# A five-stage attention chain: identity matrix on its own semaphore, four staging buffers for the first stage's weights, the next stage's weights split over groups 1 to 5

### What does this kernel compute?

```python
# x: (128, 64, 160), ctx: (128, 64, 256), all float32
x = _L0_xattn_ref(x, ctx, Wq, Wk, Wv, Wk_ip, Wv_ip, Wo, bo)
#   q = split_heads(x @ Wq.T, 20)        heads of 8
#   k, v = split_heads(ctx @ Wk.T, 20), split_heads(ctx @ Wv.T, 20)
#   out = softmax(q k^T / sqrt(8)) v;  x = out @ Wo.T + bo + x
#   (the reference's second key/value pair takes tokens past the 77th: there are none)
x = _L1_xattn_ref(x, ctx, ...)
#   n = layer_norm(x); x = x + attention(n, n)       20 heads of 64
#   n = layer_norm(x); x = x + attention(n, ctx)     20 heads of 64
#   x = geglu_ff(layer_norm(x)) + x
```

### What does the change do?

The identity is loaded first, on a semaphore `eye_in` of its own, and TensorE's first transpose waits for that one; the wait for the other plain loads moves to TensorE's first values projection and, on GpSimd, behind the first two `context_lo`; VectorE's falls away. The context is requested before x. The stage's own weights get four staging buffers. The 24 pieces of the next stage are split one after each step of groups 1 to 5, and the programs of ScalarE and VectorE are unrolled over groups 0 to 5.

```diff
-def over_groups(engine, body):
-    body(0, True, False, True)
-    body(1, True, True, True)
-    with engine.Fori(2, GROUPS - 1) as g:
+def over_groups(engine, body, unrolled=2):
+    for g in range(unrolled):
+        body(g, True, g > 0, True)
+    with engine.Fori(unrolled, GROUPS - 1) as g:
         body(g, True, True, True)
...
-    def __init__(self, nc, ctx, tag, loads, jobs):
+    def __init__(self, nc, ctx, tag, loads, jobs, depth=2, times=TIMES):
...
     def load(self, act, n):
         if n < len(self.jobs):
             source, hi, lo = self.jobs[n]
-            if n >= 2:
-                act.wait_ge(self.loads.split, self.first + n - 1)
-            act.dma_start(self.stage[n % 2][:, 0:source.shape[1]], source).then_inc(self.loads.staged[n % 2], 16)
+            if n >= self.depth:
+                act.wait_ge(self.loads.split, self.first + n - self.depth + 1)
+            act.dma_start(self.stage[n % self.depth][:, 0:source.shape[1]], source)\
+               .then_inc(self.loads.staged[n % self.depth], 16)
 
     def round_hi(self, act, n):
         if n == 0:
-            self.load(act, 0)
-        self.load(act, n + 1)
+            for first in range(self.depth - 1):
+                self.load(act, first)
+        self.load(act, n + self.depth - 1)
...
-        plain = [(identity[:], eye), (mask_sb[:], mask), (ln.bias[:], row(bo)),
+        plain = [(mask_sb[:], mask), (ln.bias[:], row(bo)),
...
-        own = Splitter(nc, ctx, tag + "_own", loads, weights.jobs)
-        splitter = Splitter(nc, ctx, tag, loads, following.jobs)
+        own = Splitter(nc, ctx, tag + "_own", loads, weights.jobs, depth=4)
+        splitter = Splitter(nc, ctx, tag, loads, following.jobs, times=[(g, s) for g in range(1, 6) for s in range(units)])
...
             def load(g):
                 if real(g - 1):
+                    sp.wait_ge(c_turned, 2 * g)
+                sp.dma_start(c_x[:], ctx_in[g]).then_inc(c_arrived, 16)
+                if real(g - 1):
                     sp.wait_ge(spread, 2 * g)
                 sp.dma_start(x[:], x_in[g]).then_inc(arrived, 16)
-                if real(g - 1):
-                    sp.wait_ge(c_turned, 2 * g)
-                sp.dma_start(c_x[:], ctx_in[g]).then_inc(c_arrived, 16)
 
             def body(g, front, tail, ahead):
                 if isinstance(g, int) and g == 0:
+                    sp.dma_start(identity[:], eye).then_inc(eye_in, 16)
                     load(0)
...
# GpSimd
-            pool.wait_ge(loads.loaded, loaded)
...
                     context_lo(0, 0)
                     context_lo(0, 1)
+                    pool.wait_ge(loads.loaded, loaded)
                     diagonal_keys(0, 0)
...
# ScalarE (VectorE likewise, with rest_lo)
-                    for half in (2 * s, 2 * s + 1):
-                        splitter.at(g, half, lambda n: splitter.round_hi(act, n))
+                    splitter.at(g, s, lambda n: splitter.round_hi(act, n))
-            over_groups(act, body)
+            over_groups(act, body, unrolled=6)
...
# VectorE
-            dve.wait_ge(loads.loaded, loaded)
...
# TensorE, first transposes of the context
-                    pe.wait_ge(loads.loaded, loaded)
+                    pe.wait_ge(eye_in, 16)
...
             def project_values(g, tp):
                 pe.wait_ge(k_in[1] if tp else q_in[1], g + 1)
+                if g == 0 and tp == 0:
+                    pe.wait_ge(loads.loaded, loaded)
```

More of the change, by code:

```diff
@@ L92, in __init__ @@
     def __init__(self, nc):
-        self.staged = [nc.alloc_semaphore(f"w_staged{i}") for i in range(2)]
+        self.staged = [nc.alloc_semaphore(f"w_staged{i}") for i in range(4)]
         self.rounded = nc.alloc_semaphore("w_rounded")
@@ L96, in __init__ @@
         self.loaded = nc.alloc_semaphore("w_loaded")
-        self.arrivals, self.jobs, self.plain = [0, 0], 0, 0
+        self.arrivals, self.jobs, self.plain = [0] * 4, 0, 0
     def plain_loads(self, sp, tiles):
@@ L130 @@
     TIMES = [(0, s) for s in range(4, UNITS)] + [(g, s) for g in (1, GROUPS - 1) for s in range(UNITS)]
-    def __init__(self, nc, ctx, tag, loads, jobs):
-        self.loads, self.jobs, self.first = loads, jobs, loads.jobs
-        self.stage = [ctx.enter_context(nc.sbuf_tensor(f"{tag}_stage{i}", [P, PIECE], F32)) for i in range(2)]
+    def __init__(self, nc, ctx, tag, loads, jobs, depth=2, times=TIMES):
+        self.loads, self.jobs, self.first, self.depth, self.times = loads, jobs, loads.jobs, depth, times
+        self.stage = [ctx.enter_context(nc.sbuf_tensor(f"{tag}_stage{i}", [P, PIECE], F32)) for i in range(depth)]
         self.arrived = []
         for n in range(len(jobs)):
-            loads.arrivals[n % 2] += 16
-            self.arrived.append(loads.arrivals[n % 2])
+            loads.arrivals[n % depth] += 16
+            self.arrived.append(loads.arrivals[n % depth])
         loads.jobs += len(jobs)
-        assert len(jobs) < len(self.TIMES)
+        assert len(jobs) < len(times)
     def load(self, act, n):
@@ L144, in load @@
             source, hi, lo = self.jobs[n]
-            if n >= 2:
-                act.wait_ge(self.loads.split, self.first + n - 1)
-            act.dma_start(self.stage[n % 2][:, 0:source.shape[1]], source).then_inc(self.loads.staged[n % 2], 16)
+            if n >= self.depth:
+                act.wait_ge(self.loads.split, self.first + n - self.depth + 1)
+            act.dma_start(self.stage[n % self.depth][:, 0:source.shape[1]], source)\
+               .then_inc(self.loads.staged[n % self.depth], 16)
     def round_hi(self, act, n):
         if n == 0:
-            self.load(act, 0)
-        self.load(act, n + 1)
+            for first in range(self.depth - 1):
+                self.load(act, first)
+        self.load(act, n + self.depth - 1)
         source, hi, lo = self.jobs[n]
-        act.wait_ge(self.loads.staged[n % 2], self.arrived[n])
-        act.activation(hi, self.stage[n % 2][:, 0:source.shape[1]], ACT.Copy).then_inc(self.loads.rounded, 1)
+        act.wait_ge(self.loads.staged[n % self.depth], self.arrived[n])
+        act.activation(hi, self.stage[n % self.depth][:, 0:source.shape[1]], ACT.Copy).then_inc(self.loads.rounded, 1)
     def rest_lo(self, dve, n):
         source, hi, lo = self.jobs[n]
-        stage, w = self.stage[n % 2], source.shape[1]
+        stage, w = self.stage[n % self.depth], source.shape[1]
         dve.wait_ge(self.loads.rounded, self.first + n + 1)
@@ L169, in at @@
     def at(self, body, step, split, behind=0):
-        if isinstance(body, int) and (body, step) in self.TIMES:
-            n = self.TIMES.index((body, step)) - behind
+        if isinstance(body, int) and (body, step) in self.times:
+            n = self.times.index((body, step)) - behind
             if 0 <= n < len(self.jobs):
@@ L1016, in ip_attention @@
         last_total = sb("last_total", [P, 2, 2, 4])
+        eye_in = sem("eye_in")
         arrived, c_arrived = sem("arrived"), sem("c_arrived")
@@ L1344, in body @@
                             ln.normalise(dve, GROUPS, t)
-                    for half in (2 * s, 2 * s + 1):
-                        splitter.at(g, half, lambda n: splitter.rest_lo(dve, n), behind=1)
-            over_groups(dve, body)
+                    splitter.at(g, s, lambda n: splitter.rest_lo(dve, n), behind=1)
+            over_groups(dve, body, unrolled=6)
         @block.tensor
```

### Where does the old version spend its time?

How to read it: one execution, slowest core, us unless ns; L and a number is a source line. 1 busy time by engine, 2 the same in 40 slices (tenths; PEclk the granted TensorE clock), 3 DMA queues, 4 the chain that set the end, 5 groups by cost and what they waited for, 6 DMA issues and landing times. The chain is left out here.

```text
span 2937.5 us, 93804 instructions
## 1 busy us (share of the span) xinstructions
PE 2757.3 (94%) x39168; PEld 2292.7 (78%) x39168; DVE 1521.5 (52%) x2929; ACT 1533.1 (52%) x2798; POOL 855.2 (29%) x744
## 2 busy tenths in 40 slices
PE   6788988799999999999999999999999999998999
PEld 4566766678888888788877888888888888887888
DVE  4666766755454445444554444444444444444554
ACT  4555555455556556555664555555555555553222
POOL 2333333322232223222331222222222222223343
PEclk7899998889999999999999999999999999999999
DMA  2121121121000000000012000000000100001221
GB/s 75 46 59 43 43 60 46 40 56 31 24 20 15 15 24 20 15 15 24 16 31 70 24 30 22 23 22 22 22 22 22 31 22 22 22 16 47 59 63 50
DMA packets 132912, 97.99 MB, mean 33 GB/s; under 512 B 5088, under 2 KB 132576, under 8 KB 132576
## 3 DMA queue, kind: packets, MB, share of 16 engines
q1 hardware_dynamic: 123936, 82.97, 9.8%
q10 hardware_dynamic: 8640, 9.70, 1.2%
HBM read 71.69 MB, written 20.97 MB: 32 GB/s over the span
## 5 line engine op out<-in xcount | busy, mean ns | idle before, releaser
L269 POOL TENSOR_TENSOR cross_sm_prob<-cross_sm_e,cross_sm_inverse 128x512 f32<-128x512 f32 x160 | 167.2, 1045 | 832.1 <-DVE cross_sm_inverse L249 825.0
L269 POOL TENSOR_TENSOR self_sm_prob<-self_sm_e,self_sm_inverse 128x512 f32<-128x512 f32 x160 | 167.3, 1046 | 671.4 <-DVE self_sm_inverse L249 671.4
L241 DVE TENSOR_REDUCE cross_sm_total<-cross_sm_e 128x8 f32<-128x512 f32 x160 | 109.3, 683 | 193.1 <-ACT cross_sm_e L253 193.1
L747 PEld LDWEIGHTS self_sm_y<-self_wo,self_outs 128*128 128x128 f32 x1280 | 182.3, 192 | 6.7 <-issue 1.4
L747 PE MATMUL self_sm_y<-self_wo,self_outs 128*128 128x160 f32 x1280 | 186.5, 302 | 1.0 <-DVE ln_xo L450 1.0
L227 DVE TENSOR_REDUCE cross_sm_top<-cross_sm_scores 128x8 f32<-128x512 f32 x160 | 110.4, 690 | 147.9 <-PE cross_sm_scores L715 144.3
L747 PEld LDWEIGHTS cross_sm_y<-cross_wo,cross_outs 128*128 128x128 f32 x1280 | 180.3, 190 | 7.0 <-issue 1.4
L747 PE MATMUL cross_sm_y<-cross_wo,cross_outs 128*128 128x160 f32 x1280 | 184.6, 300 | 1.1 <-DVE ln_xo L450 1.0
L583 ACT ACTIVATE cross_outs<-cross_sm_out 128x512 f32<-128x512 f32 x160 | 95.7, 598 | 159.4 <-PE cross_sm_out L735 159.4
L583 ACT ACTIVATE self_outs<-self_sm_out 128x512 f32<-128x512 f32 x160 | 95.6, 598 | 158.1 <-PE self_sm_out L735 158.0
L566 ACT ACTIVATE cross_keys<-cross_sm_proj 128x512 f32<-128x512 f32 x160 | 95.6, 598 | 157.0 <-PE cross_sm_proj L683 156.9
(11 more groups left out here) (202 smaller groups left out, 7640.6 us busy)
## 6 DMA issues: line engine op xcount, KB each, us to landing
x<-ln_xo SPq DMA_DIRECT2D x48, 320.0 KB, 2.5
ln_x<-x SPq DMA_DIRECT2D x48, 320.0 KB, 2.9
ln_xr<-x SPq DMA_DIRECT2D x48, 320.0 KB, 3.1
ip_c_x<-in_ctx SPq DMA_DIRECT2D x16, 512.0 KB, 5.5
cross_c_x<-in_ctx SPq DMA_DIRECT2D x16, 512.0 KB, 4.0
ip_x<-in_x SPq DMA_DIRECT2D x16, 320.0 KB, 4.1
ln_xr<-in_x SPq DMA_DIRECT2D x16, 320.0 KB, 3.7
out<-ln_xo SPq DMA_DIRECT2D x16, 320.0 KB, 2.4
```

The costliest lines, as they stand in the source:

```text
L241: dve.tensor_reduce(self.total[:, u % 2, :, :], self.e[u % 2][:], axis=AX.X, op=ALU.add)\
L269: pool.tensor_tensor(self.prob[r][:], self.e[r][:], self.inverse[:, r, :, :].unsqueeze(3).broadcast_to([P, 2, 4, 64]), ALU.mult).then_inc( ...
L747: last = pe.matmul(sm.y[:, 0:DIM], outs[:, 2 * w + z, block], wo_sb[:, u, :], start=u == 0, stop=u == UNITS - 1)
```

### What were the times without the change?

| what | value |
|---|---|
| median of 3 runs | 2943.84 us |
| profiled execution, its own time | 2939.34 us |
| its span | 2937.5 us |
| granted TensorE clock, mean over the span | 0.973 |
| PE busy | 2757.3 us (94%) |
| PE weight loads busy | 2292.7 us (78%) |
| DVE busy | 1521.5 us (52%) |
| ACT busy | 1533.1 us (52%) |
| POOL busy | 855.2 us (29%) |

### What did the forecast say?

No engine is full in the first stage; the round from scores through VectorE, ScalarE and transposes binds its steps. 2943.8 - 5.5 (start) - 16 (splits) = 2922 us, stated as 2924 since clock and phase may give some back; range 2908 to 2940.

### Faster or slower?

Change in run time: +0.45%.

The changed kernel takes 2955.56 us (median of 6 runs, 2954.89 to 2958.46) against 2943.57 us for the kernel before in its 6 runs: the ratio is 1.0045, with a 95% interval of 1.0032 to 1.0057. It is 12 us slower. The profiled execution took 2958.46 us, with a span of 2956.7 us, against 2939.34 us and 2937.5 us before; so the two traces lie 19 us apart. The granted TensorE clock is 0.973 in both. The engines do the same work: PE 2758.2 us busy, DVE 1520.2 us, ACT 1531.9 us, POOL 854.8 us.

A forecast was written before the change was run, and what follows sets the result against it.

The forecast's parts named there:

- The start: First stage's opening: transposes at about 6 us, first projection at about 13 instead of 18.9; 5 to 6 us less, on the path.
- The splits: First stage's pieces for the next stage: one a step costs 0.7 us each, 17 in all, instead of about 33; gain some 16.
- the cost of a pair: Two pieces in one step: the second waits for a transfer only just asked for, 4.04 us in the row shown.
- The other side: Strongest contrary case, first stage: pieces cost 1.65 us anywhere, 40 us; four more unrolled bodies stall some 10 us; 2955 us.

### Why was the prediction wrong?

The prediction was 2924 us, 20 us less than before; the kernel takes 2955.56 us, 12 us more (ratio 1.0045, interval 1.0032 to 1.0057).

**The main cause of the measured outcome: the context is requested ahead of x at every group.** The prediction read this swap as a matter of the start, "with the identity and the context first", and gave the other 15 groups no term. That is the step that failed. SyncE sends its requests in a burst when a group's result can be stored, in step 4; ScalarE's next step copies x, in order, ahead of that step's second copy for the transposes and of the next exponential. With the 512 KB of the context ahead of it, x lands 5.8 us after its request instead of 4.2, and the request is itself 0.55 us later. ScalarE stood 69.8 us before these copies instead of 41.1. With the swap alone in the kernel before, the kernel took 2971.45 us for 2943.95 (ratio 1.0108, interval 1.0062 to 1.0153), and with the order put back in the changed kernel it took 2930.8 us for 2955.6: 25 to 28 us, either way. In the eight groups that split nothing, a group takes 35.0 to 35.1 us in the two kernels with the context first and 31.1 to 33.1 us in the six with x first. This wait was in the trace of before, 41.1 us in all, the third-largest idle time of ScalarE in the stage, and no term of the sum came from it. With x moved ahead of one more request, the second load of x for the residual sum (`ln_xr`), the kernel before took 2931.25 us for 2945.56.

**The start** was to save 5.5 us. The transposes began at 6.18 us instead of 10.20, as estimated, but the first projection at 15.11 us instead of the estimated 13 (18.91 before), so that the first exponential came 4.5 us earlier. The projection waited for the last own pieces all the same: ScalarE rounded them at 12.42 us, in order behind its copies of the context and of x, and VectorE subtracted them after that. With the start alone changed the kernel took 2942.6 us for 2943.95, a ratio of 0.9997 with an interval of 0.9973 to 1.0021: a gain at the end is not shown, and one of 4 us is not excluded.

**The splits** were to save 16 us, with a price of 0.7 us a piece instead of 1.4. The old price was about right: with the splitting alone moved, groups 0, 1, 14 and 15 got 29.5 us shorter for 19 pieces less, 1.6 each. The new one was too low. That kernel took 2935.5 us for 2943.95 (ratio 0.9975, interval 0.9956 to 0.9995), 8.5 us less, and some 20 pieces in groups 2 to 5 cost 25 us, 1.25 each. The prediction had named the transfer that lands too late as the cost of a pair, and that wait did go; but a request of piece n+1 needs the buffer of piece n-1, which VectorE subtracts only at the end of the same step, so that ScalarE now waited for VectorE instead: in the changed kernel it stood 32.2 us before its 24 pieces, 29.6 of them for VectorE, after 36.5 us with the pairs. A third buffer, added to the changed kernel with x first, took those waits down to 2.5 us and the median from 2930.8 to 2910.45 us (the two profiled executions lie 7.9 us apart); it puts groups 2 to 5 at 140.4 us for 132.3 without pieces, 0.4 us a piece. With that buffer the estimate of 0.7 us would have been on the safe side for these groups.

**The sum** of the parts measured one at a time is 27.5 - 1.3 - 8.5 = +17.7 us, against +12 measured together; the 6 us between lie within the intervals of the parts.

**The other side** that the prediction named came out at 2955 us, nearly the measured time, from pieces at 1.65 us each wherever they stand and a 10 us stall of the four more unrolled bodies. The runs don't bear that out: the kernel with the new splitting and the unrolling, and nothing else changed, is 8.5 us faster than before, and with a third buffer pieces and unrolling together lengthen groups 2 to 5 by 8 us. No run has the unrolling alone. The number met the result by chance.

### What carries over to other kernels?

When a diff swaps two requests "for the start", read the swap in every iteration: list what one queue sends in a burst, and put first what the next step of an in-order engine needs, here x before the context and ahead even of the second load of x for the residual sum, which alone gave 14 us. Look too at what the burst itself waits for: here x's buffer was free some 25 us before the request, which stood behind the wait for a store; what moving it would give is untested. And when a wait for a transfer is removed by spacing the work, ask what the transfer's own request waits for: with two buffers and one piece requested ahead it is the consumer of the previous piece, and by the medians a third buffer was worth more (20 us) than the spacing (8.5 us).

### What did the runs show of the hardware?

The order in which SyncE issued its transfers decided by 1.6 us when a 320 KB transfer landed: 4.2 us after its request with 512 KB issued behind it, 5.8 us with them ahead, while those 512 KB landed only 0.6 us sooner (5.0 for 5.6 us). With the swap alone in the kernel before it was 5.8 and 5.2 us, with the order put back in the changed kernel 4.3 and 5.6 us. The Trainium skill, page "DMA: Bandwidth & Descriptors", section "Queues, rings and completion order", says that each DMA engine consumes the descriptors of one issuing engine's ring in the order of the ring; this case's traces agree, by those landing times. The same page adds that completion is not guaranteed to be in that order, which no run here shows.
